# Exponentials shared between a core's own token blocks, stored and loaded back transposed

### Which function is being tuned?

```python
x: [2, 8192, 1024] f32            # 16 heads of 64
def attn(x):                      # queries, keys and values are all x
    xh = x.reshape(B, T, 16, 64)
    xc = xh - mean(xh, axis=1)    # centred over the tokens
    corr = softmax(einsum('bthd,bThd->bhtT', xc, xc))
    return einsum('bhtT,bThd->bthd', corr, xh)
def ffn(x):                       # q(.) rounds to small floats
    h = relu(q(q(x) @ q(w1).T + q(b1)))
    y = q(q(h) @ q(w2).T + q(b2))
    return where(keep, y / 0.8, 0)
x = x + attn(layernorm(x))
x = x + ffn(layernorm(x))
```

### Which lines change?

In stages 1, 2 and 3 a block no longer makes scores and exponentials against the keys of the core's earlier blocks. Those exponentials were made in the earlier block's stage, with the roles of query and key exchanged. The earlier stage now stores each such tile to DRAM (Ed), and the later stage loads 512 keys x 256 columns of it through a transposing DMA into one of two buffers te and weighs the values with it. A stage has 32, 30, 28 and 26 phases a pair. 12, 8 and 4 of a pair's tiles are stored in stages 0, 1 and 2, and 4, 8 and 12 transposed tiles are loaded in stages 1, 2 and 3: 192 stores and 192 loads of 256 KB in all. The order of the keys is changed so that the stored tiles are spread over the pair, the exponential writes its tile in another column order, the e buffers become eight, the feed-forward matmuls are laid out anew over fewer phases, and the loads of weight pieces in stage 0 are issued phase by phase.

```diff
-NE = 4
+NE = 8
+NTE = 2
+KS = SW // 128
+PHS = [(NKT - KS * s) // 2 for s in range(NS)]
+def key_order(s):
+    later = list(range(KS * (s + 1), KS * NS))
+    other = list(range(KS * s, KS * (s + 1))) + list(range(KS * NS, NKT))
+    if not later:
+        return other
+    n = len(later) + len(other)
+    spots = {2 + (2 * j + 1) * (n - 6) // (2 * len(later)) for j in range(len(later))}
+    return [later.pop(0) if i in spots else other.pop(0) for i in range(n)]
+def stored(s, j):
+    return KS * (s + 1) <= KEYS[s][j] < KS * NS
+def earlier_at(s):
+    at = [[] for _ in range(PHS[s])]
+    for j in range(KS * s):
+        at[2 + (2 * j + 1) * (PHS[s] - 3) // (2 * KS * s)].append(j)
+    return at
+QUEUE = [(n, j) for n in range(NP, NPAIR) for j in range(KS * (n // NP))]
...
+    def store_e(n, j):
+        s, p = n // NP, n % NP
+        k = 2 * PH0[n] + j
+        kt = KEYS[s][j]
+        sp.wait_ge(S["exp"], k + 1)
+        sp.dma_start(out=t["Ed"][p, BLOCKS.index((s, kt // KS)), kt % KS], in_=t["e"][k % NE]
+                     ).then_inc(S[f"s_e{k % NE}"], 16)
...
+    def load_t(m):
+        n, j = QUEUE[m]
...
+        if m >= NTE:
+            sp.wait_ge(S["avt"], m - NTE + 1)
+        block = t["Ed"][p, BLOCKS.index((j // KS, s))].rearrange("a b c -> (a b) c")
+        q = j % KS
+        sp.dma_start_transpose(out=t["te"][m % NTE], in_=block[:, q * 256:(q + 1) * 256]
+                               ).then_inc(S[f"l_t{m % NTE}"], 16)
...
             if s == 0:
-                for j in range(p * 8 + 2, min(p * 8 + 10, 64)):
-                    load_wpiece(j)
+                for i in range(PHS[s]):
+                    if i in W_PHASES and p * 8 + W_PHASES.index(i) + 2 < 64:
+                        load_wpiece(p * 8 + W_PHASES.index(i) + 2)
+                    for j in (2 * i, 2 * i + 1):
+                        if stored(s, j):
+                            store_e(n, j)
                 continue
...
+                for j in (2 * i, 2 * i + 1):
+                    if stored(s, j):
+                        store_e(n, j)
+                for j in EARLIER[s][i]:
+                    m = QUEUE.index((n, j)) + NTE
+                    if m < len(QUEUE):
+                        load_t(m)
...
                 if k >= NE:
                     a.wait_ge(S["av"], (k - NE) // 2 + 1)
-                a.activation(t["e"][k % NE], t["sc"][k % 2], AF.Exp, bias=t["shift"], scale=1.0
-                             ).then_inc(S["exp"], 1)
+                if stores[k % NE]:
+                    a.wait_ge(S[f"s_e{k % NE}"], 16 * stores[k % NE])
...
+                a.activation(t["e"][k % NE].rearrange("p (q h c) -> p h q c", q=4, h=2, c=128),
+                             t["sc"][k % 2].rearrange("p (h q c) -> p h q c", q=4, h=2, c=128),
+                             AF.Exp, bias=t["shift"], scale=1.0).then_inc(S["exp"], 1)
...
+    def weigh(n, kt, e, start, stop):
+        vb = t["vres"][n] if n < 7 else t["vb"][(n + 1) % 2]
+        for h in range(2):
+            if start and n:
+                te.wait_ge(S["ev_nv"], 2 * (n - 1) + h + 1)
+            for q in range(4):
+                ins = te.matmul(t["nv"][h][:, q, :], e[:, q, h, :],
+                                vb[:, 1 + kt * VC + h * HD:1 + kt * VC + (h + 1) * HD],
+                                start=(start and q == 0), stop=(stop and q == 3))
+        return ins
...
+    def values_earlier(n, j):
+        m = QUEUE.index((n, j))
+        te.wait_ge(S[f"l_t{m % NTE}"], 16 * (m // NTE + 1))
+        e = t["te"][m % NTE].rearrange("p h (q c) -> p q h c", q=4, c=128)
+        weigh(n, j, e, False, False).then_inc(S["avt"], 1)
...
-    nc = bass.Bass("TRN2", target_bir_lowering=False)
+    nc = bass.Bass("TRN2", target_bir_lowering=False, dynamic_dma_scratch_size=4096)
```

More of the change, by code:

```diff
@@ L50 @@
 NG = T // SW
-NPH = NKT // 2
 NPAIR = NS * NP
 NT = 4
-NE = 4
+NE = 8
+NTE = 2
 W1R, W2R = 3, 2
@@ L63 @@
 ATT_PH = 2
+KS = SW // 128
+PHS = [(NKT - KS * s) // 2 for s in range(NS)]
+PH0 = [sum(PHS[j // NP] for j in range(n)) for n in range(NS * NP + 1)]
+BLOCKS = [(a, b) for a in range(NS) for b in range(a + 1, NS)]
+def key_order(s):
[6 more added lines that the diff above has]
+    return [later.pop(0) if i in spots else other.pop(0) for i in range(n)]
+KEYS = [key_order(s) for s in range(NS)]
+def stored(s, j):
[5 more added lines that the diff above has]
+    return at
+EARLIER = [earlier_at(s) for s in range(NS)]
+QUEUE = [(n, j) for n in range(NP, NPAIR) for j in range(KS * (n // NP))]
 R4_K, R4_C = 2.0 ** 20, 1.25 * 2.0 ** -6
@@ L74, in ffn_schedule @@
 def ffn_schedule():
-    at = [[] for _ in range(NPAIR * NPH)]
+    at = [[] for _ in range(PH0[NPAIR])]
+    busy = [len(x) for r in range(NPAIR) for x in EARLIER[r // NP]]
     for fs in range(NS - 1):
         work = [(fs, u, k) for u in range(NU) for k in range(last_k(u) + 1)]
-        lo = (fs + 1) * NP * NPH
+        lo = PH0[(fs + 1) * NP]
+        n = PH0[(fs + 2) * NP] - lo
         if fs == NS - 2:
-            parts = ((work[:-LATE * 32], 26, 254),)
+            parts = ((work[:-LATE * 32], 26, n - 2),)
         else:
-            parts = ((work[:-32], 26, 261), (work[-32:], 265, 282))
+            parts = ((work[:-32], 26, n + 5), (work[-32:], n + 9, n + 26))
         for part, a, b in parts:
-            for i, x in enumerate(part):
-                at[lo + a + i * (b - a) // len(part)].append(x)
+            each = (len(part) + sum(busy[lo + a:lo + b])) / (b - a)
+            room, i = 0.0, 0
+            for g in range(lo + a, lo + b):
+                room += each - busy[g]
+                while i < len(part) and i < room - 0.001:
+                    at[g].append(part[i])
+                    i += 1
+            at[lo + b - 1] += part[i:]
     return at
@@ L127, in aux_plan @@
     for n in range(NP, NPAIR):
-        for i in range(NPH):
+        for i in range(PHS[n // NP]):
             if i == ATT_PH:
@@ L133, in aux_plan @@
                 take(("sum", n // NP - 1, 1), running | {banks["sum", n // NP - 1, 0]})
-            for fs, u, k in FFN_AT[n * NPH + i]:
+            for fs, u, k in FFN_AT[PH0[n] + i]:
                 if (fs, u) not in AUX:
@@ L155, in units_ending, with ffn_units_after @@
     return [(fs, u) for fs, u, k in FFN_AT[g] if k == last_k(u)]
-def ffn_units_after(g):
-    i = g % NPH
+def ffn_units_after(n, i):
+    g = PH0[n] + i
     if i in (0, 1):
@@ L221, in load_k @@
             sp.wait_ge(S["s_v1"], 16 * 3)
-        sp.wait_ge(S["qk"], (n - 1) * NKT)
+        sp.wait_ge(S["qk"], 2 * PH0[n - 1])
         sp.dma_start(out=t["kb"][n % 2], in_=t["Kd"][n % NP]).then_inc(S[f"l_k{n % 2}"], 16)
     def load_v(n):
-        sp.wait_ge(S["av"], (n - 1) * NPH)
+        sp.wait_ge(S["av"], PH0[n - 1])
         sp.dma_start(out=t["vb"][(n + 1) % 2], in_=t["Vd"][n % NP]).then_inc(S[f"l_v{(n + 1) % 2}"], 16)
@@ L251, in load_mask @@
                      ).then_inc(S[f"l_mk{n % 2}"], 16)
+    stores = [0] * NE
+    needed = {}
+    def store_e(n, j):
[5 more added lines that the diff above has]
+                     ).then_inc(S[f"s_e{k % NE}"], 16)
+        stores[k % NE] += 1
+        needed[n] = list(stores)
+    def load_t(m):
+        n, j = QUEUE[m]
+        s, p = n // NP, n % NP
+        if j == 0:
+            for i in range(NE):
+                if needed[n - NP][i]:
+                    sp.wait_ge(S[f"s_e{i}"], 16 * needed[n - NP][i])
+        if m >= NTE:
[4 more added lines that the diff above has]
+                               ).then_inc(S[f"l_t{m % NTE}"], 16)
     sp.wait_ge(S["s_v7"], 16 * NG)
@@ L265, in sync_program @@
                     sp.wait_ge(S["s_v0"], 16)
-                    sp.wait_ge(S["av"], NPH)
+                    sp.wait_ge(S["av"], PH0[1])
                     sp.dma_start(out=t["vb"][0], in_=t["Vd"][7]).then_inc(S["l_v0"], 16)
@@ L275, in sync_program @@
             if s == 0:
-                for j in range(p * 8 + 2, min(p * 8 + 10, 64)):
-                    load_wpiece(j)
+                for i in range(PHS[s]):
[4 more added lines that the diff above has]
+                            store_e(n, j)
                 continue
             if p == 0:
+                if s == 1:
+                    for m in range(NTE):
+                        load_t(m)
                 load_k(n + 1)
@@ L292, in sync_program @@
                     load_v(n + 1)
-                if p == 0 and i == 27:
+                if p == 0 and i == 25:
                     load_w2(s - 1, 1)
                     load_mask(s - 1, 1)
-                for fs, u in units_ending(n * NPH + i):
+                for j in (2 * i, 2 * i + 1):
[4 more added lines that the diff above has]
+                    if m < len(QUEUE):
+                        load_t(m)
+                for fs, u in units_ending(PH0[n] + i):
                     if u + W1R < NU1:
@@ L370, in gpsimd_program @@
             else:
-                for i in range(NPH):
```

(60 more changed lines are left out.)

### What did one profiled run look like?

One profiled execution on the slowest core, in us unless ns is written; L12 is line 12 of the kernel. 1 busy time (PEld: TensorE's weight loads), 2 busy tenths in 40 slices (PEclk: granted clock), 3 DMA queues, 4 the chain that ended last, 5 costly groups with the idle time before them and its releaser, 6 DMA issues.

```text
span 2259.9 us, 63800 instructions; the slowest of 8 cores (2250.7 to 2259.9 us)
## 1 busy us (share of the span) xinstructions
PE 1992.3 (88%) x23700; PEld 1079.4 (48%) x23700; DVE 1169.9 (52%) x1665; ACT 2022.1 (89%) x2253; POOL 215.9 (10%) x257
## 2 busy tenths in 40 slices
PE   1258888888889999999999999999999899999776
PEld 1235455555445555555555555555554455555333
DVE  5756777777655655111376653111654453113872
ACT  3479899999999999999999999999998899997641
POOL 3410111111100000000000000000000000000000
PEclk9999999999999999999999999999999999999888
DMA  8957555655533333233433332333333322412333
GB/s 269 319 174 225 184 180 185 178 180 183 192 122 119 119 119 109 102 133 133 146 115 104 106 114 91 133 124 108 131 126 109 112 99 102 132 58 67 112 126 112
DMA packets 62166, 313.54 MB, mean 139 GB/s; under 512 B 8112, under 2 KB 12208, under 8 KB 47536
## 3 DMA queue, kind: packets, MB, share of 16 engines
q1 hardware_dynamic: 53424, 282.16, 38.6%
q0 software_dynamic: 8448, 27.30, 3.0%
HBM read 250.45 MB, written 58.99 MB: 137 GB/s over the span
## 4 chain that ended last, share of the span: by engine, by line
ACT 42%; PE 33%; DVE 9%; issue 8%; DMA 6%; ACTq 1%; DVEq 0%; SPq 0%; POOL 0%; POOLq 0%
ACT e L683 40%; PE aux L855 11%; PE sc L754 11%; PE nv L790 10%; DMA xb<-x_tok 3%; DMA wl<-w_piece 2%; DVE st L410 1%; ACTq L682 1%; DVE tc L397 1%; ACT vall L663 1%; DVE tz L583 1%; PE aux L819 1%; DMA w1t<-w1q 1%; DVE tb L396 0%; DMA b2q<-b2f 0%
## 5 line engine op out<-in xcount | busy, mean ns | idle before, releaser
L683 ACT ACTIVATE e<-sc 128x1024 bf16<-128x1024 f32 x2048 | 1891.0, 1107 | 50.4 <-PE sc L754 44.4
L754 PE MATMUL sc<-kb 64*128 64x512 bf16 x4096 | 807.9, 383 | 88.8 <-ACT e L683 72.7
L790 PEld LDWEIGHTS nv<-vb,e 128*128 128x128 bf16 x12800 | 538.0, 98 | 285.9 <-issue 202.8
L790 PE MATMUL nv<-vb,e 128*128 128x65 bf16 x12800 | 661.4, 195 | 3.8 <-DVE att L453 2.2
L754 PEld LDWEIGHTS sc<-kb 64*128 64x128 bf16 x4096 | 245.7, 93 | 364.5 <-issue 324.4
L855 PE MATMUL aux<-xq,w1t 128*128 128x512 bf16 x1024 | 356.6, 389 | 29.8 <-DVE resid L466 13.4
L855 PE MATMUL aux<-hq,w2t 128*128 128x512 bf16 x960 | 327.3, 386 | 11.1 <-DMA w2t<-w2q 9.6
L790 PE MATMUL nv<-vall,e 128*128 128x65 bf16 x3584 | 186.4, 195 | 0.3 <-DVE att L453 0.3
L508 DVE TENSOR_SCALAR ta<-aux,b1q 128x512 f32<-128x512 f32 x96 | 71.9, 749 | 218.5 <-PE aux L855 218.5
L527 DVE TENSOR_SCALAR ta<-aux,b2q 128x512 f32<-128x512 f32 x22 | 16.5, 751 | 314.6 <-PE aux L855 314.3
L855 PEld LDWEIGHTS aux<-xq,w1t 128*128 128x128 bf16 x1024 | 98.2, 97 | 151.7 <-issue 127.5
(11 more groups left out here) (98 smaller groups left out, 1198.8 us busy)
## 6 DMA issues: line engine op xcount, KB each, us to landing
vb<-Vd SPq DMA_DIRECT2D x25, 2080.5 KB, 10.4
kb<-Kd SPq DMA_DIRECT2D x24, 2048.0 KB, 9.4
xb<-x_tok SPq DMA_DIRECT2D x16, 2048.0 KB, 11.3
wl<-w_piece SPq DMA_DIRECT2D x64, 512.0 KB, 4.2
w1t<-w1q SPq DMA_DIRECT2D x128, 256.0 KB, 3.1
w2t<-w2q SPq DMA_DIRECT2D x32, 1024.0 KB, 5.4
Kd<-kb SPq DMA_DIRECT2D x8, 2048.0 KB, 10.6
Vd<-vall SPq DMA_DIRECT2D x7, 2080.5 KB, 16.7
```

The lines of the kernel that those rows point to most:

```text
L683: a.activation(t["e"][k % NE], t["sc"][k % 2], AF.Exp, bias=t["shift"], scale=1.0).then_inc(S["exp"], 1)
L754: ins = te.matmul(t["sc"][k % 2][:, h * SW:(h + 1) * SW], kb[rows, kt * 128:(kt + 1) * 128], kb[rows, s * SW:(s + 1) * SW], start=True, st ...
L790: ins = te.matmul(t["nv"][h][:, q, :], e[:, h * SW + q * 128:h * SW + (q + 1) * 128], vb[:, 1 + kt * VC + h * HD:1 + kt * VC + (h + 1) * H ...
```

### What were the times without the change?

| | before |
|---|---|
| time, median of 3 runs (lowest to highest) | 2258.22 us (2258.13 to 2259.19) |
| the profiled execution's own time | 2261.43 us |
| its span (slowest of 8 cores) | 2259.9 us |
| ScalarE (ACT) busy | 2022.1 us, 89% |
| TensorE matmul (PE) busy | 1992.3 us, 88% |
| VectorE (DVE) busy | 1169.9 us, 52% |
| DMA moved, mean rate | 313.54 MB, 139 GB/s |
| hardware queue q1, share of 16 engines | 38.6% |
| chain that ended last, by engine | ACT 42%, PE 33%, DVE 9% |
| the exponential (L683), 2,048 of them | 1891.0 us busy |

### What happened to the run time?

New time over old: 1.0273, so slower.

| | before | after |
|---|---|---|
| time, median (lowest to highest) | 2258.70 us (2258.13 to 2259.58) | 2317.74 us (2317.38 to 2326.14) |
| ratio of after to before | | 1.0273, 95% interval 1.0245 to 1.0301 |
| span of the profiled run, slowest core | 2259.9 us | 2315.8 us |
| median span of the eight cores | 2254.9 us | 2306.0 us |
| mean granted TensorE clock by core | 0.984 to 0.986 | 0.945 to 0.954 |

A forecast was written before the change was run, and what follows sets the result against it. The prediction took ScalarE to bound the attention stages, TensorE close behind and limiting stages 2 and 3 after the change. Losses of 135 us against 107 gained gave 2286, shaded to 2275 us, range 2190 to 2400.

The forecast's parts named there:

- The gain of the saved work: Stages 1 to 3: with 192 tiles removed and TensorE limiting stages 2 and 3, 107 us gained if nothing waits.
- Its 480 us for every stage before: Attention stages before the change: each estimated at 480 us, from 512 tiles at 0.937 us.
- ScalarE's 178 us: Attention stages: removing 192 of 2,048 tiles saves 178 us for ScalarE alone.
- The wait in stage 0: Stage 0: first stored exponential lands late behind K and V stores; ScalarE stalls some 6 us a pair, 50 us in all.
- The queue in order: The one hardware queue: in order, so a 256 KB load behind K and V stores lands after 15.0 us, not about 3.
- The losses in stages 1 to 3: Stages 1 to 3: late loads cost 20, 10 and 40 us, plus 15 us for transposes slower than plain copies.
- the 15 for the transposes: Transposing loads: 15 us added because they move slower than plain copies, which no row prices.
- The sum: Whole kernel: 135 us lost against 107 gained, so 2258 + 28 = 2286 us.
- the shading for overlap: Whole kernel: 2286 us lowered to 2275 because some waits will overlap.
- The other side: Whole kernel: small transfers pass large ones, losses shrink to about 40 us, near 2190 us; faster by over 0.2%: 0.41.

### Why was the prediction right in its direction and short in its size?

**The cause.** ScalarE waits for the stores that must free the buffers of its exponentials, in stage 0, where it is the limit and nothing was removed. With the stores kept but reading a constant tile, so that ScalarE waited for none, the kernel took 2215 us instead of 2318: the wait and what follows from it cost about 103 us. With no stores and loads at all it took 2162 us, so the saved work is worth 98 us against the 2260 of the kernel before. Between the two lie the 53 us that the traffic costs without the wait. 103 + 53 - 98 is 58, and the change costs 59 us by the median of its three lowest runs, 63 by that of all four. These three terms are differences between the same runs and so must add up; what each of them is worth is what the runs show.

**The gain of the saved work.** It was put at 107 us, from 0.33, 0.22 and 0.34 us for TensorE's pieces of a tile, with TensorE the limit in stages 2 and 3. The run without traffic gained 98, or 99 by its stages. By stage the prediction's times said 23, 35 and 52 us (110 in all, not 107); measured were 15, 27 and 47, and 10 in the tail, which no term had. Its 480 us for every stage before was 15 us short in stage 3, which took 495.5. The size held to a tenth, with the tail's help, and so did the reading that ScalarE's 178 us would not be had in full.

**The wait in stage 0.** This is the step that failed, by its size: "ScalarE stalls some 6 us a pair, 50 us over the stage". The stage lost 103 us, 88 of them (median of eight cores, 83 to 92) in ScalarE's waits for stores. The mechanism was seen: the pair's first stored tile is issued behind K and V, lands 14.5 us later, and is waited for eight tiles on. Three things were left out of its size.
- Not every pair is the same. In pairs 2 to 6 of the slowest core the first stored tile cost 2.7 to 8.0 us, 4.9 on the mean, somewhat less than the 6 forecast. Pairs 1 and 7 have a third transfer of 2 MB at their start, and pair 0 two weight pieces just ahead of its two; the waits there were 12.9, 14.8 and 12.7 us. That makes 65 us over the stage instead of 50.
- SyncE also issues the weight pieces, and waits for their buffers. Stores placed behind such a wait went out 2 to 3 us late, and behind a transfer of 512 KB, and ScalarE waited 18 us more for them on that core. With the stores issued by ScalarE itself these waits were gone and stage 0 took 32 us less, though the first store of pair 2 still took 14.2 us. The prediction gave this part nothing.
- A stall costs more than its wait. TensorE came back at a clock of 0.50 after 5.6 us of idleness, and its score matmuls took 0.61 us instead of 0.39 for four tiles. In stage 0 the mean clock fell from 0.99 to 0.89, and came back to 0.98 when the waits were gone. The stage lost 15 us beyond ScalarE's waits for stores; how much of that is the clock was not measured apart.

**The queue in order.** The prediction laid the lateness to one queue in which transfers pass in order. In the change SyncE's transfers did land in the order of issue, all but one of the 222 in the first 760 us of the slowest core. But that was too narrow a reason: on a queue of its own the same store was as late, 14.2 us. The work that the 16 engines already hold fits as the cause; it was not shown apart. Cutting K and V into eight pieces took this store from 14.5 to 2.0 us and stage 0 from 584 to 550, and shifted some of the wait to stores among the pieces. With the cut and the early issue together stage 0 took 519 us and the kernel 2258.

**The losses in stages 1 to 3.** 20, 10 and 55 us were put down, the last with 15 for transposing. Against the run without traffic they were 12, 9 and 28. With plain loads in place of transposing ones the kernel took 16 us less, 9 of them found in stages 2 and 3, so the 15 for the transposes was about right or somewhat high. The rest of stage 3 was put too high: TensorE waited 19.8 us for transposed tiles there, not 40. What else makes up the 28 us of stage 3 was not taken apart; they stayed at 27 when no store was waited for.

**The sum.** 135 us of losses against 107 of gain gave 28, and the shading for overlap took it to 17. The measured losses are 103 in stage 0 and 49 after it. The later stages' losses, put 36 too high, hid part of the one in stage 0, 53 too low; the gain was 8 too high. So the direction was in part luck: with the later losses at their measured 49 us, the other terms as they stood (50 lost in stage 0, 107 gained) would have said 8 us faster. The shading went the wrong way as well: in stage 0, where ScalarE is the limit, the loss was larger than its waits, not smaller. 103 + 49 - 99 is 53; the medians of eight spans differ by 51 us, and the timed 59 are those of the slowest core, which in the profiled runs stands 10 us above the median after the change and 5 before; the rest lies between runs.

**The other side.** For a kernel that ends faster the small transfers would have had to pass between the large ones. They did not: in a stall with the engines 94% busy the store took 12.8 us. The price named for that way was 2190 us; without ScalarE's wait for stores the kernel took 2215.

### What carries over to other kernels?

When an engine that sets the pace must wait for a store to free its buffer, count the time to landing behind the largest transfer that can be under way, not the median. Here the median was 3.8 us, and eight buffers gave about 6.4 us from the end of a tile to the next use of its buffer (seven tiles of 0.92 us), while the first stores of a pair took up to 22.9 us. A ring of more buffers was not run. Look for every stage in which the new work is put, and price it where the limiting engine has no slack, even if the saving comes elsewhere. Here, cutting the large transfers into pieces helped, a second queue by itself did not make the first store land sooner, and an issuing engine that also waited for other things made its stores late.

### What did the runs show that was not expected?

- A 256 KB store issued behind two of 2 MB landed after 14.5 us from the same queue and 14.2 us from another engine's queue.
- A transposing load holds the engines longer than a plain one. Queue q1 was busy 60.2% of 2315.8 us with the transposing loads and 51.8% of 2309.2 us with plain ones: 198 us of all 16 engines for 192 loads, 1.0 us more for each 256 KB. Landing took 4.2 us against 3.2, and SyncE spent 1.22 us on issuing one against 0.32.
- The same stores from a second queue waited longer in stages 1 and 2 (stage 1 500 us against 478). The cause is open.
- The tail after the last exponential is 10 to 12 us shorter in every kernel with the new order of work, with or without the traffic. It was not taken apart.
